# An attention and feed-forward layer on eight cores: the last unit's outputs turned like the others, and the feed-forward work of the first half moved ahead

**Profile.** The page is one execution under the profiler, slowest core; times in us unless marked ns, Lnnn a source line. Parts: engine busy times, 40 slices in busy tenths (PEclk is TensorE's granted clock), DMA queues, the critical chain, the costliest instruction groups (busy, mean ns, idle before and its releaser), DMA issues.

```text
span 90.3 us, 2256 instructions; the slowest of 8 cores (88.8 to 90.3 us)
## 1 busy us (share of the span) xinstructions
PE 78.8 (87%) x640; PEld 41.2 (46%) x640; DVE 59.9 (66%) x130; ACT 53.1 (59%) x113; POOL 10.6 (12%) x36
## 2 busy tenths in 40 slices
PE   2998999998799999999999999997979986789900
PEld 1374632233243444454544455463435646579800
DVE  4107969999999299989899897923201175363590
ACT  3327749022278299596895968929995710957010
POOL 6400008600101001001010010003000000000120
PEclk9999999999855599999999999999999999999997
DMA  0987058770002003011030000000000000000003
GB/s 13 279 188 251 24 80 150 155 129 19 0 0 59 4 2 65 0 40 20 2 65 0 2 4 2 11 0 5 0 7 0 0 0 0 0 7 0 0 0 116
DMA packets 4295, 3.84 MB, mean 43 GB/s; under 512 B 572, under 2 KB 3772, under 8 KB 4284
## 3 DMA queue, kind: packets, MB, share of 16 engines
q1 hardware_dynamic: 4140, 3.44, 17.1%
q10 hardware_dynamic: 144, 0.26, 0.9%
HBM read 1.71 MB, written 0.26 MB: 22 GB/s over the span
## 4 chain that ended last, share of the span: by engine, by line
PE 79%; DVE 10%; issue 5%; ACT 2%; DVEq 1%; ACTq 0%
PE ps_a L304 18%; PE ps_o L341 17%; PE ps_b L323 11%; PE ps_b L253 5%; PE ps_a L253 4%; PE ps_m L376 3%; DVE neg_max L675 2%; PE ps_a L354 2%; DVE sums_recip L724 2%; PE ps_b L260 2%; PE ps_a L441 1%; PE ps_a L270 1%; PE ps_m L368 1%; DVE result L718 1%; PE ps_m L283 1%
## 5 line engine op out<-in xcount | busy, mean ns | idle before, releaser
L675 DVE TENSOR_REDUCE neg_max<-ps_a 128x1 f32<-128x512 f32 x64 | 40.0, 683 | 4.3 <-PE ps_a L304 4.1
L565 ACT ACTIVATE probs<-ps_b 128x512 f32<-128x512 f32 x60 | 32.4, 598 | 9.6 <-PE ps_b L323 9.2
L304 PE MATMUL ps_a<-k_stack,q_stack 64*128 64x512 bf16 x64 | 22.7, 406 | 1.5 <-DVE neg_max L675 0.8
L323 PE MATMUL ps_b<-q_stack,k_stack 64*128 64x256 bf16 x120 | 21.1, 286 | 0.2
L341 PE MATMUL ps_o<-probs,v_ones 128*32 128x256 f32 x256 | 18.0, 399 | 0.0
L304 PEld LDWEIGHTS ps_a<-k_stack,q_stack 64*128 64x128 bf16 x64 | 6.0, 95 | 15.0 <-issue 14.2
L341 PEld LDWEIGHTS ps_o<-probs,v_ones 128*32 128x32 f32 x256 | 7.8, 112 | 4.8 <-issue 2.5
L323 PEld LDWEIGHTS ps_b<-q_stack,k_stack 64*128 64x128 bf16 x120 | 7.3, 96 | 4.7 <-issue 3.0
L821 POOL CAST max_parts<-neg_max 128x8 bf16<-128x8 f32 x7 | 1.3, 190 | 36.6 <-DVE neg_max L675 36.6
L253 PE MATMUL ps_b<-warm 128*128 128x512 bf16 x15 | 5.3, 387 | 0.0
L253 PE MATMUL ps_a<-warm 128*128 128x512 bf16 x8 | 3.6, 628 | 1.6 <-DVE warm L631 1.6
(11 more groups left out here) (128 smaller groups left out, 98.3 us busy)
## 6 DMA issues: line engine op xcount, KB each, us to landing
q_stack<-q_parts SPq DMA_DIRECT2D x14, 64.0 KB, 2.3
k_stack<-k_parts SPq DMA_DIRECT2D x6, 128.0 KB, 3.5
w_int<-ffn_in SPq DMA_DIRECT2D x1, 576.0 KB, 7.8
pick<-pick_in SPq DMA_DIRECT2D x1, 384.0 KB, 5.3
later<-later_in SPq DMA_DIRECT2D x1, 320.5 KB, 6.8
xT<-xT_in ACTq DMA_DIRECT2D x1, 256.0 KB, 3.1
out<-result SPq DMA_DIRECT2D x2, 128.0 KB, 1.9
first<-first_in SPq DMA_DIRECT2D x1, 129.5 KB, 2.9
```

Of the source, the lines that this page charges most:

```text
L304: pe.matmul(ps_a[:, n % BANKS, :], q_stack[rows, half, g, j // 2, P * t:P * (t + 1)], k_stack[rows, p, :], start=True, stop=True).then_inc ...
L323: last = pe.matmul(b_bank(m)[:, HALF * i:HALF * (i + 1)], k_stack[rows, p, k0:k0 + P], q_stack[rows, half, g, j // 2, :], start=True, stop ...
L565: act.activation(probs[:, u % 2, kp, j, :], b_bank(m), ACT.Exp, scale=SCORE_SCALE).then_inc(exp_done, 1)
L675: dve.tensor_reduce(neg_max[:, u % 2, j % 2, at:at + 1], ps_a[:, n % BANKS, :], AX.X, ALU.max, negate=True).then_inc(a_reduced, 1)
```

**Timings so far.**

| what | value |
|---|---|
| median of 3 runs | 92.05 us |
| profiled execution, its own time | 91.85 us |
| its span, slowest core (core 3) | 90.3 us |
| spans of the eight cores | 88.8 to 90.3 us |
| TensorE busy | 78.8 us (87%) |
| VectorE busy | 59.9 us (66%) |
| ScalarE busy | 53.1 us (59%) |
| GpSimd busy | 10.6 us (12%) |
| granted TensorE clock, core 3, 25 to 31 us | 0.50 |
| granted TensorE clock, core 3, 32 to 86 us | 1.00 |
| TensorE, VectorE busy from 21 to 25 us, core 3 | 3.10, 3.97 us of 4 |

**Reference program.**

```python
def attention(x):                       # x: 8 x 512 x 128, 16 heads of 8
    q, k, v = split(x @ in_w.T + qkv_bias)
    scores = einsum('bhsd,bhtd->bhst', qh, kh) / sqrt(8)
    out = softmax(scores) @ vh
    return out @ out_w.T + out_b
x = layernorm(x + attention(x))
h = silu(x @ w_gate.T) * (x @ w_up.T)   # hidden 384, weights int / 127
x = layernorm(x + h @ w_down.T)
```

**Change tried.** The last unit's value products now come after all its scores. Its outputs take the way of the other units: VectorE copies them, TensorE turns them, VectorE divides them, and the whole of half 1's rows is turned and projected at once. `sum_probs`, the 128x256 reciprocal and the split projection are gone. The turn of unit 6, half 1's residual and the gate and up products of half 0 are put around the last value products; the down products of half 0 come before and after the projection of half 1. ScalarE loads the table of SiLU first and does half 0's three, then that of the root, then SiLU again and the root again. On VectorE the hidden products of half 0 come before statistics of half 1, and half 0's second norm between those of half 1's feed-forward part. The residual of the second norm is read from x1 and not from x1T. The maxima of unit 7 are turned at step 1 of unit 6. In the steps 1 to 3 of unit 0, a product of the unused warm tile (128x512, bf16) stands before each of the six `score_a`.

```diff
-SPREAD_AT, FILL = 9, 3
-SHIFT_AT, KEEP_SHIFT_AT = 3, 1
+SPREAD_AT, FILL, WARM_STEPS = 9, 3, (1, 4)
+SHIFT_AT, KEEP_SHIFT_AT, LAST_SHIFT_AT = 3, 1, 1
...
-        ps_s = ps_a[:, 0, :]
-        y1 = (ps_a[:, 0, 0:P], ps_a[:, 1, 0:P]), (ps_a[:, 1, 0:P], ps_b[:, 0, 0:P])
-        y2 = (ps_a[:, 0, 0:P], ps_o[:, 0:P]), (ps_a[:, 1, 0:P], ps_b[:, 0, 0:P])
-        gate_banks = (ps_b[:, 1, :], ps_b[:, 2, :], ps_a[:, 2, :]), (ps_a[:, 1, :], ps_b[:, 0, :], ps_m)
-        up_banks = tuple(bank[:, HALF:2 * HALF] for bank in gate_banks[0]), gate_banks[0]
+        y1 = ps_a[:, 0, 0:P], ps_a[:, 1, 0:P]
+        y2 = (ps_a[:, 2, 0:P], ps_a[:, 2, P:2 * P]), y1
+        gate_banks = ps_b[:, 0, :], ps_b[:, 1, :], ps_b[:, 2, :]
+        up_banks = tuple(bank[:, HALF:2 * HALF] for bank in gate_banks), (ps_o[:, 0:HALF], ps_m[:, 0:HALF], ps_b[:, 0, HALF:2 * HALF])
...
-            def sum_probs(kt):
-                kp, i = divmod(kt, 2)
-                if kt == 0:
-                    pe.wait_ge(all_ones_set, 1)
-                    pe.wait_ge(x1_made, 1)
-                if i == 0:
-                    pe.wait_ge(exp_done, TILES * (UNITS - 1) + J * (kp + 1))
-                for j in range(J):
-                    last = pe.matmul(ps_s[OROWS * j:OROWS * (j + 1), 0:HALF], all_ones[:, :],
-                                     probs[:, (UNITS - 1) % 2, kp, j, HALF * i:HALF * (i + 1)], start=(kt == 0), stop=(kt == KT - 1))
-                if kt == KT - 1:
-                    last.then_inc(last_sums, 1)
...
-            def x1_in(half, *free):
-                for banks_free in free:
-                    pe.wait_ge(*banks_free)
-                for t in range(NT):
-                    pe.matmul(y2[half][t], x1T[:, half, t * P:(t + 1) * P], ident, start=True, stop=False)
-
-            def down(half, c):
+            def x1_in(half, t):
+                pe.matmul(y2[half][t], ident, x1[:, half, t, :], start=True, stop=False)
+
+            def down(half, c, t):
                 pe.wait_ge(hidden_done, C * half + c + 1)
-                for t in range(NT):
-                    last = pe.matmul(y2[half][t], hidden[:, half, c, t * P:(t + 1) * P],
-                                     w_ffn[:, 2, c * P:(c + 1) * P], start=False, stop=(c == C - 1))
-                if c == C - 1:
+                last = pe.matmul(y2[half][t], hidden[:, half, c, t * P:(t + 1) * P],
+                                 w_ffn[:, 2, c * P:(c + 1) * P], start=False, stop=(c == C - 1))
+                if (c, t) == (C - 1, NT - 1):
...
+                    if WARM_STEPS[0] <= m < WARM_STEPS[1]:
+                        keep_warm_in(ps_o[:, :], 1)
...
-                if (u, s) == (G + 2, 0):
+                if (u, s) == (G + 2, 1):
                     residual_in(0, (a_reduced, UNITS * TILES))
+                if (u, s) == (G + 2, 2):
                     project_out(0)
                 if (u, s) == (UNITS - 1, 1):
                     turn_x1(0, (o_rows_made, UNITS - 2))
-                if s == SHIFT_AT and u + 1 < UNITS:
+                if s == (SHIFT_AT if u < G + 2 else LAST_SHIFT_AT) and u + 1 < UNITS:
                     turn_shift(u + 1, (shift_filled[0], 2) if u == 0 else (shift_kept, 1) if u == 1 else (o_rows_made, u - 1))
                 if s == 3 and u >= 1:
                     for kt in (2, 3):
                         weigh_values(u - 1, kt)
                 if (u, s) == (G + 1, 3):
                     turn_rows(0, (shift_kept, u + 1))
-                if s == TURN_AT and u >= 1:
-                    turn_outputs(u - 1, (rows_kept, 1) if u == G + 1 else (shift_kept, u + 1) if u < G + 2 else (shift_kept, UNITS - 1) if u == G + 2 else (o_rows_made, u - 1))
-                if (u, s) == (UNITS - 1, 6):
-                    for kt in (0, 1):
-                        weigh_values(u, kt)
-                if (u, s) == (UNITS - 1, 6):
-                    sum_probs(0)
-                    sum_probs(1)
-                if (u, s) == (UNITS - 1, 7):
-                    turn_rows(1, (o_rows_made, UNITS - 1))
-                    residual_in(1, (x1_made, 1), (exp_done, UNITS * TILES - BANKS))
-                    gate(0, 0, (exp_done, UNITS * TILES - BANKS + 1))
-
-            sum_probs(2)
-            sum_probs(3)
-            weigh_values(UNITS - 1, 2)
-            weigh_values(UNITS - 1, 3)
+                if s == TURN_AT and 1 <= u < UNITS - 1:
+                    turn_outputs(u - 1, (rows_kept, 1) if u == G + 1 else (shift_kept, u + 1))
+
+            residual_in(1, (x1_made, 1))
+            turn_outputs(UNITS - 2, (x1T_kept, 1))
+            for kt in (0, 1):
+                weigh_values(UNITS - 1, kt)
+            gate(0, 0, (exp_done, UNITS * TILES - BANKS))
+            for kt in (2, 3):
+                weigh_values(UNITS - 1, kt)
+            up(0, 0)
+            gate(0, 1, (exp_done, UNITS * TILES - BANKS + 1))
+            up(0, 1)
+            turn_outputs(UNITS - 1, (o_rows_made, UNITS - 1))
+            gate(0, 2, (exp_done, UNITS * TILES - BANKS + 2))
+            up(0, 2)
+            turn_rows(1, (o_rows_made, UNITS))
+            pe.wait_ge(exp_done, UNITS * TILES)
+            x1_in(0, 0)
+            for c in range(C - 1):
+                down(0, c, 0)
             project_out(1)
-            project_last()
-            up(0, 0)
-            gate(0, 1, (exp_done, UNITS * TILES - 1))
-            up(0, 1)
-            gate(0, 2, (exp_done, UNITS * TILES))
-            up(0, 2)
+            down(0, C - 1, 0)
+            x1_in(0, 1)
+            for c in range(C):
+                down(0, c, 1)
             turn_x1(1, (rows_kept, 2))
-            x1_in(0, (sums_inverted, 1), (o_last_made, 1))
-            gate(1, 0)
-            gate(1, 1)
-            down(0, 0)
-            gate(1, 2)
-            down(0, 1)
-            up(1, 0)
-            up(1, 1)
-            down(0, 2)
-            up(1, 2)
-            x1_in(1, (silu_done, C + 2))
-            for c in range(C):
-                down(1, c)
+            for t in range(NT):
+                x1_in(1, t)
+            gate(1, 0, (hidden_done, 1))
+            gate(1, 1, (hidden_done, 2))
+            up(1, 0, (o_kept, UNITS))
+            gate(1, 2, (hidden_done, C))
+            up(1, 1, (x1T_kept, 2))
+            for t in range(NT):
+                down(1, 0, t)
+            up(1, 2, (silu_done, C + 1))
+            for c in range(1, C):
+                for t in range(NT):
+                    down(1, c, t)
...
-            act.activation(primer[:, 0:1], eps[:, 0:1], ACT.Sqrt)
-            deviation(norm1, mv1, std1)
-            act.activation(primer[:, 1:2], eps[:, 0:1], ACT.Silu)
+            act.activation(primer[:, 0:1], eps[:, 0:1], ACT.Silu)
             for c in range(C):
                 gate_silu(0, c)
+            act.activation(primer[:, 1:2], eps[:, 0:1], ACT.Sqrt)
+            deviation(norm1, mv1, std1)
+            act.activation(primer[:, 2:3], eps[:, 0:1], ACT.Silu)
             for c in range(C):
                 gate_silu(1, c)
-            act.activation(primer[:, 2:3], eps[:, 0:1], ACT.Sqrt)
+            act.activation(primer[:, 3:4], eps[:, 0:1], ACT.Sqrt)
             deviation(norm2, mv2, std2)
...
-            def invert_sums():
-                dve.wait_ge(last_sums, 1)
-                dve.reciprocal(sums_recip[:, :], ps_s[:, 0:HALF]).then_inc(sums_inverted, 1)
-
-            def finish_last():
-                dve.wait_ge(sums_inverted, 1)
-                dve.wait_ge(pv_done, 2 * UNITS)
-                dve.tensor_tensor(o_last[:, :], ps_o[:, 0:HALF], sums_recip[:, :], ALU.mult).then_inc(o_last_made, 1)
+            def keep_outputs(u):
+                dve.wait_ge(pv_done, 2 * u + 2)
+                dve.wait_ge(o_turned, u - 1)
+                dve.tensor_copy(o_raw[:, u % 2, :], ps_o[:, 0:HALF]).then_inc(o_kept, 1)
...
+            keep_outputs(UNITS - 1)
+            hidden_product(0, 0)
+            sums_inverse(UNITS - 1)
+            finish_heads(UNITS - 1)
+            hidden_product(0, 1)
             keep_rows(1)
-            invert_sums()
-            finish_last()
+            hidden_product(0, 2)
             statistics_1(1)
             inverse(norm1, std1, rstd1)
-            normalize(1, x1, y1[1], norm1, rstd1, x1_made)
+            normalize(1, x1, y1, norm1, rstd1, x1_made)
             keep_x1T(1)
-            for c in range(C):
-                hidden_product(0, c)
+            statistics_2(0)
             for c in range(C):
                 hidden_product(1, c)
-            statistics_2(0)
+            normalize(0, result, y2[0], norm2, rstd2, result_made)
             statistics_2(1)
-            normalize(0, result, y2[0], norm2, rstd2, result_made)
             inverse(norm2, std2, rstd2)
```

More of the change, by code:

```diff
@@ L63 @@
 WQ, WK, BIAS_Q, BIAS_K, ONES, FIRST = 0, P, 2 * P, 2 * P + 1, 2 * P + 2, 2 * P + 3
-WV, WO, WO_LAST, V_BIAS, IDENT, O_BIAS, LATER = 0, P, 2 * P, 3 * P, 4 * P, 5 * P, 5 * P + 1
-EARLY_ROWS = (G - 1) * J * HD
```

(103 more changed lines are left out.)

**After the run.** New time over old: 0.9938, so faster.

The kernel after takes 91.45 us (median, 91.25 to 91.52, 4 runs), against 92.09 us before (4 runs). The ratio is 0.9938, with a 95% interval of 0.9914 to 0.9962: 0.3 to 0.8 us faster, where 3.9 us were forecast. The profiled execution took 91.41 us. Medians are of all executions; the ratios and their intervals leave out the few in which one half of the chip ran slow, such as the one of 94.05 us before.

A forecast was written before the change was run, and what follows sets the result against it. The prediction took one TensorE and VectorE chain to bound the stretch behind the last scores, and a falling clock to act in the first unit: 92.05 - 2.4 (tail) - 1.4 (first unit) = 88.2 us, range 86.6 to 89.8 us.

The forecast's parts named there:

- a tail that gives 2.4 us: Behind the last scores: 0.8 us to the projection's end and 1.8 us behind x1T's copy, 2.6 us, taken as 2.4 us.
- a first unit that gives 1.4 us: In unit 0: six fillers in TensorE's idle time shorten or delay the clock's fall, 0 to 2.8 us, taken as 1.4 us.
- the strongest way to the other side: Between projection and half 1's gate products: clock falls, about 4 us of products double, fillers bring nothing, 93.6 us; slower, chance 0.05.
- half clock costs nearly what it withholds: First unit: cores differ by 1.5 us in span and 0.016 in mean clock, about 1.4 us of full clock.
- To the projection of half 1: Tail, up to the projection's end: last exponential about 1.5 us earlier, end near 75.1 us against 75.9 us, 0.8 us gained.
- The new chain of copy, turn, division, second turn, copy and projection: Tail, behind value products expected to end near 70.8 us: some 3.9 us, replacing sum products and the 1.77 us reciprocal.
- Behind the copy of x1T: Tail, to the last down product: 6.0 us with both halves, about 4.2 us with half 1 alone, 1.8 us gained.

**Why the prediction was wrong: the tail gained a third of what was forecast, and a fall of the clock undid it.**

The time was forecast at 88.2 us (86.6 to 89.8), from a tail that gives 2.4 us and a first unit that gives 1.4 us. It is 91.45 us, 1.65 us above the range. The direction was right; the term of the tail failed, in two ways. The sum took its 2.4 us as if TensorE kept its clock there, with nothing in it for a fall: the fall cost 1.58 us. And with the clock kept the new tail gave 0.83 us and not 2.4, which is 1.57 us more of the miss. The kernel with its clock kept took 89.87 us, at the upper edge of the range: the size of the tail used the range up, and the fall took the time out of it.

**The main cause.** The new order of the tail lets TensorE idle while half 1's first norm is made, since half 0's gate and up products, which stood in that wait before, have moved ahead of it. TensorE works 1.04 us of the 3 us from 76 us, where it worked 2.53 us, and on three of eight cores of the profiled execution the granted clock then goes from 1.00 to 0.50. In each of the other three executions the slowest core had the mean clock of those cores (0.977 or 0.978), so most likely at least one fell every time. On such a core the way from the copy of x1T (half 1's first norm, turned) to the last down product of the feed-forward part took 6.68 us; on a core that kept its clock it took 5.04 us. With eight unread products put into those waits and nothing else changed, the kernel took 89.87 us, and all eight cores of its profile had 5.04 to 5.05 us there. The two ratios to before are apart by more than their intervals (0.9914 to 0.9962, and 0.9728 to 0.9783). The fall therefore cost 1.58 us of the time (91.45 - 89.87). The prediction named this fall as the strongest way to the other side, with a price of 4 us, if all the products behind the wait ran at half clock, and gave a chance of 0.05 to a slower time. What fell was a part of them, for 1.64 us (6.68 - 5.04). The weight given to it was what was wrong: the kernel before already fell in the first unit, right behind a stretch in which TensorE worked 0.65 to 0.84 of each us, and the prediction itself expected TensorE's idle time in the tail to grow.

The Trainium skill, in "TensorE: Matmul & The Clock Gate", Part 1, describes a gate that passes half of the pulses or all of them, depending on how busy TensorE has been; by this page what the new order had to be asked was where it leaves TensorE idle. The trace agrees with the two levels: the pair of gate or up products takes 0.85 us at 0.50 and 0.43 us at 1.00.

**The first unit, 1.4 us: the size came true, partly by luck.** Six unread products before the maxima's score products took that fall away on all eight cores, and in the kernel before, alone, they bring 1.45 us (92.15 to 90.70 us; 1.0 to 1.8 us by the interval). But the prediction had reasoned that half clock costs nearly what it withholds, and took half of at most 2.8 us, in case the products only shortened or delayed the fall. They removed it whole, and it had cost less than that price: two misses that cancel. From the first exponential to the last maximum, core 3 had 36.97 us before, with about 6.8 us at half clock; after, every core has 35.80 to 35.83 us. So the fall cost 1.16 us of that core's span, about a sixth of its length and not half. With the granted clock at 0.54 from 24 to 29 us, VectorE's maxima still filled 4.87 of the 5 us, since TensorE's score products run ahead of them; only from 29 to 31 us did VectorE run dry, busy for 0.72 of 2 us. The price of nearly all that is withheld had been read from two cores, 88.8 us at clock 0.972 and 90.3 us at 0.956. Of those 1.5 us, 0.92 us is a later start (first exponential at 20.34 and 21.26 us), and only 0.62 us lies in the stretch with the fall (36.35 and 36.97 us).

**The tail with its clock kept, 2.4 us forecast: 0.83 us.** This is the difference between the old tail and the new one with filled waits, both with the first unit's products (90.70 - 89.87); by the ends of the two intervals it lies between 0.2 and 1.5 us. In the spans the two halves of the term are these:

- To the projection of half 1, 0.8 us were forecast. From the last maximum to the copy of x1T, with the projection and the norm in it, the kernel before needs 21.22 us and the one after 21.40 us: 0.18 us were lost. The last exponential comes 1.19 us earlier, counted from the last maximum (12.84 to 11.65 us), not 1.5 us. From its end to the projection's end it takes 6.18 us instead of 4.81 us, 1.37 us more, where 0.7 us more had been counted (1.5 - 0.8). The new chain of copy, turn, division, second turn, copy and projection was sized well: 3.9 us and some delay were expected, from 70.8 to 75.1 us; 4.38 us were measured (70.65 to 75.03 us). What was missed is that TensorE itself is the bound up to its start: the last value products end 1.81 us after the last exponential (70.65 - 68.84), not 1.2 us, behind a residual of 0.68 us and a gate product of 0.63 us in the same queue.
- The forecast's figures of 75.1 and 75.9 us compared the ends of the projection. After, it ends at 75.03 us on core 5. That looks like a hit, but 1.16 us of the way there is the first unit's clock, which the forecast had as a term of its own and not in its 75.1 us. The kernels have to be compared from the last maximum on.
- Behind the copy of x1T, 1.8 us were forecast (6.0 to 4.2 us) and 1.17 us came where the clock was kept (6.21 to 5.04 us; the 6.0 us run from the first gate product at 79.70 us, and not from the end of the copy). With one half alone the products no longer cover each other's hand-overs: the two gate products take 1.10 us together, and the last hidden product stands alone on the chain, 0.43 us between two hand-overs.

**The sum.** From 92.1 us: 1.45 us for the first unit and 0.83 us for the tail give 89.8 us, the upper end of the range forecast, and the fall of 1.58 us makes 91.4 us of it. The three are steps from one measured kernel to the next, so they must add up; what each holds is shown by the stretches above. The new tail without the first unit's products took 92.38 us against 92.15 us before, with a ratio of 0.9987 to 1.0037: the tail's gain and its loss cancel.

**What to carry to other kernels.**

Work of another tile that stands in a wait may be what keeps TensorE's clock. Before moving it ahead, look at how much of the wait stays filled, and at what stands right behind it; unread products in a wait that is on the chain anyway cost nothing that the stretches here show, and they made more (1.45 and 1.58 us) than the reordering did (0.83 us). Compare chains of two kernels from a common event behind the last other change, and look at every core of every run: when one kernel's cores divide into 87.2 and 89.9 us, the order of the work alone doesn't make the time. Before a difference of two cores is put down to the clock, take off the difference of their starts: here it was 1.0 of the 2.7 us, and 0.92 of the 1.5 us from which the prediction took its price.

**What the runs showed of the hardware.**

- The clock fell in the tail although TensorE had no idle time longer than 1.52 us there: on core 5 it worked 1.04 of the 3 us before. Core 3, with the same instructions 0.14 us later, and core 7, with them 1.02 us earlier, kept their clock there. Which core falls changes from run to run: cores 0, 2 and 5 in the profiled one, and by the mean clocks core 4, then cores 3 and 4, then core 5 in the others. The Trainium skill, in "TensorE: Matmul & The Clock Gate", Part 1, says that the point at which the clock changes varies from run to run of one kernel with the phase of the gate, which doesn't begin with the kernel. The cores of this case agree in so far as the same program falls on some and not on others; that a phase is behind it, no run here shows.
- The time is that of the slowest of eight cores, so one that falls is enough. Two of eight cores fell in the profile of the new tail without the first unit's products, three of eight in that of the kernel after.
- What a stretch at half clock costs depends on who is the bound. In the first unit it cost 1.16 us of about 6.8 us on core 3 before, where VectorE was busy through most of it (0.5 to 1.2 us over the eight cores, and 1.0 to 1.9 us with the new tail alone); in the tail, where TensorE was the bound, it cost 1.64 us at a granted clock of 0.57 from 79 to 83 us. That stretch shows TensorE busy all the time: a full row of busy time isn't work at full speed.
